# Attention maxima in pairs on 64-row halves, from a second copy of the query and key products

## What was changed

The maxima are taken from stacks of 64 rows, and two units are issued one behind the other, one on rows 0 to 63 and one on rows 64 to 127 of the array. For this the stacks lie in 64 rows, and a second pair of tensors (copies) holds the same products on the other half; it lies where a feed-forward weight comes later. Pairs come before and behind the four scores of a quad. The score product takes 66 or 128 rows, and scores have four PSUM banks; the output has one bank in place of two, and is copied out in five pieces a head. The first stage writes head 0's stacks and copies from SBUF as it goes, and the values stay in SBUF with no trip through memory. Two weights are loaded in the last head.

```diff
+VW = DK + 1
+HV = NB * VW + 3
+V_COLUMNS = H * HV + Q4 - VW
+assert (H - 1) * HV >= FB * F
+HP = P // 2
 PART_Q = (0, 0, 1, 1)
 PART_K = (0, 1, 0, 1)
-def load_stacks(sp, qk_d, h, stack, cols, loaded):
-    for quad in range(len(PART_Q)):
-        to = slice(quad * Q4, quad * Q4 + DK)
-        for st, part, row in zip(stack, (PART_Q[quad], PART_K[quad]), (h * DK, h * DK + D)):
-            sp.dma_start(st[to, cols].bitcast(F32), qk_d[part, bass.ds(row, DK), cols]).then_inc(loaded, 16)
-def project(nc, io, qk_d, v_d, ident, causal, stacks, qk_stored, v_stored, first_loaded):
+TILE_STORES = 16 * (2 + 2 * 2 * len(PART_Q))
+def tile_kept(t):
+    return (t % 2, TILE_STORES * (t // 2 + 1 + ST_CR))
+def home(h):
+    return h % 2 * HP
+def load_queries(sp, qk_d, h, st, base, cols, loaded):
+    for part in range(2):
+        one = qk_d[part, h * DK:(h + 1) * DK, cols]
+        sp.dma_start(st[base + part * Q4:base + (part + 1) * Q4, cols].bitcast(F32),
+                     one.unsqueeze(0).to_broadcast([2] + list(one.shape))).then_inc(loaded, 16)
+def load_keys(sp, qk_d, h, st, base, cols, loaded):
+    for n in range(2):
+        sp.dma_start(st[base + n * Q4:base + (n + 1) * Q4, cols].bitcast(F32),
+                     qk_d[:, D + h * DK:D + (h + 1) * DK, cols]).then_inc(loaded, 16)
...
+                    for pair, base in ((stacks[0], home(0)), (copies, home(1))):
                         for quad in range(len(PART_Q)):
-                            to = slice(quad * Q4, quad * Q4 + DK)
-                            for st, part, m in zip(stacks[0], (PART_Q[quad], PART_K[quad]), (0, KD)):
-                                sp.dma_start(st[to, S - TOK:S].bitcast(F32), (hi, lo)[part][0:DK, u, m].bitcast(F32)
-                                             ).then_inc(first_loaded[1], 16)
+                            to = slice(base + quad * DK, base + (quad + 1) * DK)
+                            for st, part, m in zip(pair, (PART_Q[quad], PART_K[quad]), (0, KD)):
+                                sp.dma_start(st[to, t * TOK:(t + 1) * TOK].bitcast(F32),
+                                             (hi, lo)[part][0:DK, u, m].bitcast(F32)).then_inc(qk_stored[u], 16)
                     for part, src in ((0, hi), (1, lo)):
-                        sp.dma_start(qk_v[part, :, :, bass.ds(t * TOK, TOK)],
+                        sp.dma_start(qk_v[part, :, :, t * TOK:(t + 1) * TOK],
                                      src[:, u].bitcast(F32)).then_inc(qk_stored[u], 16)
-                    hold(sp, v_done, t * VP + VP + V_CR, passed)
-                    sp.dma_start(v_d[:, :, bass.ds(t * CB, CB), :].rearrange("h p c e -> p h c e"),
-                                 vst[:]).then_inc(v_stored, 16)
...
-M_ROW = 3 * Q4 + DK
-K_MAX = 3 * Q4 + DK
+M_ROW = (HP, 0)
+K_ROWS = (HP + 2, P)
...
-PSUM_SCORES, N_SCORES = 0, 3
-PSUM_SIDE, N_SIDE = 3, 3
-PSUM_OUT = 6
+PSUM_SCORES, N_SCORES = 0, 4
+PSUM_SIDE, N_SIDE = 4, 3
+PSUM_BITS = 6
+PSUM_OUT = 7
...
+def upper(unit):
+    return all(sb_ >= NB // 2 and t0 >= S // 2 for sb_, t0, _, _ in unit)
 def side_plan():
     low = max_units(1)
-    rest = ([("max", 0, u) for u in low[HEAD_START:]] + [("max", 1, u) for u in max_units(0)]
-            + [("max", 1, u) for u in low[:HEAD_START]])
-    full = CB * (NQ - CB) - 1
-    plan = [(n if n < full else full + (n - full) * (TILES - full) // (len(rest) - full), unit)
-            for n, unit in enumerate(rest)]
-    done = [max(at for at, u in plan if u[1] == ahead and half_of(u) == half) for ahead, half in ((0, 1), (1, 0))]
-    plan.append((done[0] + 2 * CB, ("turn", 0, 1)))
-    plan.append((done[1] + 2 * CB, ("turn", 1, 0)))
-    plan.sort(key=lambda x: x[0])
+    high = sorted(max_units(0), key=lambda unit: not upper(unit))
+    row = ([("max", 0, u) for u in low[HEAD_START:]] + [("max", 1, u) for u in high]
+           + [("max", 1, u) for u in low[:HEAD_START]])
+    plan = [(SLOTS[n // 2], n % 2, unit) for n, unit in enumerate(row)]
+    done = [max(at for at, _, u in plan if u[1] == ahead and half_of(u) == half) for ahead, half in ((0, 1), (1, 0))]
+    plan.append((done[0] + 4, 2, ("turn", 0, 1)))
+    plan.append((done[1] + 4, 2, ("turn", 1, 0)))
+    plan.sort(key=lambda x: x[:2])
     return plan
+def last_tile(unit):
+    return max(piece[0] for piece in unit) // CB
+SLOTS = list(range(2 * (NQ - CB))) + list(range(2 * (NQ - CB), 2 * NQ, 2))
...
                 def head(h, u):
-                    if not is_last(h):
-                        if is_first(h):
-                            for odd in range(2):
-                                sp.wait_ge(qk_stored[odd], 32 * (NT // 2 + ST_CR))
-                        else:
-                            hold(sp, scores_made, h * TILES, passed)
-                        load_stacks(sp, qk_d, h + 1, stacks[1 - u], slice(0, S), stack_loaded)
-                        if not is_first(h):
-                            hold(sp, values_made, h * NQ, passed)
-                        load_v(h + 1, 1 - u)
-                    if not is_first(h):
-                        store(h - 1, 1, range(CB), 2)
-                    for n, (_, (kind, ahead, half)) in enumerate(SIDE):
-                        if kind != "turn" or not unit_kept(SIDE[n][1], h):
-                            continue
-                        load_rows((u + ahead) % 2, half, side_index(h, n))
-                        if is_first(h) and ahead == 0:
-                            load_ffn()
-                    if not is_last(h):
-                        store(h, 0, range(CB), 1)
+                    own, following = [n for n, x in enumerate(SIDE) if x[-1][0] == "turn"]
+                    if h == 0:
+                        for t in (NT - 2, NT - 1):
+                            odd, count = tile_kept(t)
+                            sp.wait_ge(qk_stored[odd], count)
+                        for at in (1, 0):
+                            load_stack(1, at)
+                            load_copies(1, at)
+                    elif h < H - 1:
+                        hold(sp, scores_made, h * TILES, passed)
+                        load_stack(h + 1, 0)
+                    else:
+                        hold(sp, values_made, h * NQ, passed)
+                        load_weight("h2")
+                    if h > 0:
+                        store(h - 1, 1, range(CB), CB + 1)
+                    load_rows(h, 1, side_index(h, own))
+                    if h == 0:
+                        load_ffn()
+                    if h < H - 2:
+                        for at in (1, 0):
+                            sp.wait_ge(copies_loaded[1 - at], (h + 1) * 16 * LOADS)
+                            load_copies(h + 2, at)
+                    if h == H - 1:
+                        load_weight("h1")
+                    else:
+                        store(h, 0, range(CB), CB)
+                        load_rows(h + 1, 0, side_index(h, following))
+                        if h < H - 2:
+                            load_stack(h + 2, 1)
...
+                            if c == CB // 2:
+                                if g == 1 and h > 0:
+                                    copy_out(h - 1, 1, slice(0, P), NQ)
+                                for turned in range(CB):
+                                    if g == CB * (NT - turned) + 1:
+                                        copy_out(h, 0, slice(turned * Q4, (turned + 1) * Q4), g - 1)
                             nc.scalar.activation(probs[:, n % N_PROBS, c0:TOK],
                                                  ps[:, PSUM_SCORES + n % N_SCORES, c0:TOK],
                                                  ACT.Exp, scale=SCALE).then_inc(probs_made, 1)
-                        if g == 1 and not is_first(h):
-                            copy_out(h - 1, 1, slice(0, P), NQ)
-                        if g == CB * (NT - CB + 1) + 1 and is_last(h):
-                            copy_out(h, 0, slice(P - Q4, P), g - 1)
-                        if g == LATER_QUADS + 1:
-                            copy_out(h, 0, slice(0, P - Q4 if is_last(h) else P), g - 1)
...
-                def make(unit, bank, h, u, index, free):
+                def side(unit, group, h, index):
                     kind, ahead, what = unit
-                    wait(pe, side_used, free)
+                    bank = side_bank(index)
+                    wait(pe, side_used, index - (N_SIDE - 1))
                     if kind == "max":
-                        q_st, k_st = stacks[(u + ahead) % 2]
+                        q_st, k_st = stacks[(h + ahead) % 2] if group == (h + ahead) % 2 else copies
+                        rows = slice(group * HP, (group + 1) * HP)
                         for sb_, t0, w, col in what:
-                            mm = nc.tensor.matmul(ps[:, bank, col:col + w], q_st[0:K_MAX, sb_ * P:(sb_ + 1) * P],
-                                                  k_st[0:K_MAX, t0:t0 + w], start=True, stop=True)
```

(140 more changed lines are left out.)

65 lines of the change are left out of this document (30 added, 35 removed).

## What the kernel has to compute

```python
# x [1, 4096, 256], 16 heads of 16, all float32
h = layernorm(x)
q, k, v = split_heads(h @ w_q + b_q), split_heads(h @ w_k + b_k), split_heads(h @ w_v + b_v)
scores = where(causal, -inf, einsum('bhsd,bhtd->bhst', q, k) / 4)
attn = einsum('bhst,bhtd->bhsd', softmax(scores), v)
x = x + layernorm(merge_heads(attn) @ w_o + b_o)
# feed-forward: ternary weights, width 1024, scale per output
h = layernorm(x)
h = silu(lin(h, w1)) * lin(h, w2)
h = gelu(lin(gelu(lin(h, h1)), h2))          # exact gelu
out = x + layernorm(lin(h, w3))
```

## Baseline

| | before |
|---|---|
| time, median of 3 | 2613.77 us |
| profiled execution | 2612.31 us, span 2610.6 us |
| mean granted TensorE clock | 0.98 |
| first score product of head 0 starts | 200.7 us |
| last values product ends | 1905.9 us |
| TensorE (PE) busy | 2525.7 us, 97% |
| VectorE (DVE) busy | 1925.5 us, 74% |
| ScalarE (ACT) busy | 1410.8 us, 54% |
| GpSimd (POOL) busy | 170.7 us, 7% |

### Profiler output for the unedited kernel

One profiled execution on the slowest core, in us unless ns is written; L12 is line 12 of the kernel. 1 busy time (PEld: TensorE's weight loads), 2 busy tenths in 40 slices (PEclk: granted clock), 3 DMA queues, 4 the chain that ended last, 5 costly groups with the idle time before them and its releaser, 6 DMA issues. The chain is left out here.

```text
span 2610.6 us, 37937 instructions
## 1 busy us (share of the span) xinstructions
PE 2525.7 (97%) x12866; PEld 1535.4 (59%) x12866; DVE 1925.5 (74%) x4321; ACT 1410.8 (54%) x2729; POOL 170.7 (7%) x524
## 2 busy tenths in 40 slices
PE   6799999999999999999999999999979999999998
PEld 3445555555555555555555555555358888888887
DVE  7598887888878888788887888887554666567553
ACT  1206666666666666666666666666733333324331
POOL 3000100101001010010100100101000000000000
PEclk9959999999999999999999999999989999999999
DMA  5977303033030230311303213030000100011000
GB/s 179 267 237 221 49 11 46 3 44 45 1 46 9 38 46 1 46 19 28 46 1 46 28 19 46 1 46 6 18 29 25 33 26 16 25 33 32 9 1 17
DMA packets 60919, 120.07 MB, mean 46 GB/s; under 512 B 10000, under 2 KB 41232, under 8 KB 57872
## 3 DMA queue, kind: packets, MB, share of 16 engines
q1 hardware_dynamic: 60736, 117.72, 21.5%
HBM read 83.09 MB, written 45.35 MB: 49 GB/s over the span
## 5 line engine op out<-in xcount | busy, mean ns | idle before, releaser
L655 DVE TENSOR_REDUCE a_part_max<-ps 128x1 f32<-128x512 f32 (+3 forms) x2176 | 1277.4, 638 | 301.2 <-PE ps L735 296.4
L622 ACT ACTIVATE a_probs<-ps 128x512 f32<-128x512 f32 (+3 forms) x2304 | 1128.3, 564 | 632.2 <-PE ps L777 628.9
L777 PE MATMUL ps<-q_stack,k_stack 128*128 128x512 f32 (+3 forms) x2304 | 922.1, 411 | 7.6 <-ACT a_probs L622 5.8
L735 PE MATMUL ps<-k_stack,q_stack 112*128 112x512 f32 (+3 forms) x2304 | 864.5, 399 | 25.5 <-DMA k_stack<-qk_parts 23.6
L777 PEld LDWEIGHTS ps<-q_stack,k_stack 128*128 128x128 f32 x2304 | 428.3, 189 | 556.6 <-ACT a_probs L622 469.8
L758 PE MATMUL ps<-a_probs,a_v 128*32 128x512 f32 (+3 forms) x4608 | 592.7, 569 | 0.0
L735 PEld LDWEIGHTS ps<-k_stack,q_stack 112*128 112x128 f32 x2304 | 445.3, 195 | 143.1 <-DVE a_part_max L655 28.4
L1158 PE MATMUL ps<-q_stack,ffn_h 128*128 128x512 f32 x1024 | 400.7, 391 | 0.0
L1158 PE MATMUL ps<-k_stack,ffn_h 128*128 128x512 f32 x1024 | 398.7, 389 | 0.0
L599 POOL TENSOR_SCALAR_AFFINE_SELECT a_probs<-a_probs 128x128 f32<-128x128 f32 x512 | 148.3, 295 | 1730.0 <-ACT a_probs L622 1726.7
L1158 PEld LDWEIGHTS ps<-q_stack,ffn_h 128*128 128x128 f32 x1024 | 192.2, 188 | 40.0
(11 more groups left out here) (83 smaller groups left out, 1126.7 us busy)
## 6 DMA issues: line engine op xcount, KB each, us to landing
q_stack<-qk_parts SPq DMA_DIRECT2D x60, 256.0 KB, 10.7
k_stack<-qk_parts SPq DMA_DIRECT2D x60, 256.0 KB, 12.4
qk_parts<-p_hi SPq DMA_DIRECT2D x8, 1024.0 KB, 4.2
qk_parts<-p_lo SPq DMA_DIRECT2D x8, 1024.0 KB, 6.6
v_rows<-p_vst SPq DMA_DIRECT2D x8, 1024.0 KB, 7.8
a_v<-v_rows SPq DMA_DIRECT2D x16, 512.0 KB, 18.4
ffn_h<-raw_h SPq DMA_DIRECT2D x2, 4096.0 KB, 22.3
p_xin<-in_x SPq DMA_DIRECT2D x8, 512.0 KB, 8.2
```

Of the source, the lines that this page charges most:

```text
L622: nc.scalar.activation(probs[:, n % N_PROBS, c0:TOK], ps[:, PSUM_SCORES + n % N_SCORES, c0:TOK], ACT.Exp, scale=SCALE).then_inc(probs_made, 1)
L655: last = nc.vector.tensor_reduce(part_max[:, sb_, t0 // TOK:t0 // TOK + 1], ps[:, bank, col:col + w - on], AX.X, ALU.max)
L735: mm = nc.tensor.matmul(ps[:, bank, col:col + w], q_st[0:K_MAX, sb_ * P:(sb_ + 1) * P], k_st[0:K_MAX, t0:t0 + w], start=True, stop=True)
L777: nc.tensor.matmul(ps[:, PSUM_SCORES + n % N_SCORES, c0:TOK], k_st[:, kb * P:(kb + 1) * P], q_st[:, j * TOK + c0:(j + 1) * TOK], start=Tru ...
```

## Expected

TensorE was taken to bound a head, with no slack. From 2614 us, 140 for the heads and 25 for the start were subtracted, giving about 2449; the forecast was 2445 us, range 2375 to 2530.

## Timing with the edit

The kernel now needs 3.8% more time.

The changed kernel takes 2720.18 us (median of four, 2699.34 to 2740.2) against 2613.87 us: a ratio of 1.0381, with a 95% interval of 1.0318 to 1.0445. It is slower. Its times spread far more than those of the kernel before (2612.2 to 2614.16 us), and they rise as the mean granted TensorE clock falls: 2699.34 us at 0.947, 2714.31 at 0.943, 2726.04 at 0.941, 2740.2 at 0.936. The ratio leaves out the last of these, the slowest. The profile is that of the quickest.

A forecast was written before the change was run, and what follows sets the result against it.

The forecast's parts named there:

- The pairs and the order around them: Attention heads: a head falls from about 106 to 97 us, saving 140 us over 15.5 head equivalents.
- Pairs overlap: Maximum products on separate 64-row halves: expected to work together, removing about 17 us a head.
- What a change of shape costs: Attention heads: more changes of array shape add about 4 us a head, with 0.1 us seen at each.
- The single output bank: Attention heads: values wait for a ScalarE copy five times a head, adding about 3 us.
- Ahead of head 0: Before the first head's scores: keeping products and values in SBUF should save about 25 us.
- The rival: Attention heads: pairs do not overlap, about 7 us a head added, about 2700 us; chance of slower 0.07.
- the term of the pairs: Attention heads: maxima are half of 70 us of products at 0.233 us each; pairing removes about 17 us.

## Afterwards

### Why the prediction was wrong

It said 2445 us, with 2375 to 2530, and the kernel takes 2720.18 us, where the one before takes 2613.87. The main cause of the slowdown is the granted clock. The changed kernel ran its attention stage at half clock (1.2 in place of 2.4 GHz) for 173 us, where the kernel before did so for 3.3, and that is about 64 of the 87 us by which the two profiled executions differ: 33 us in head 0, 31 in later heads. Another 14.5 are waits for loads in head 0. The clock was taken to stay as it was, and no term of the sum stood for it or for those waits.

The main cause of the missing gain is another one. The pairs and the order around them were to save 140 us; at full clock the heads together take 4.5 us more than before (108.0 us for 106.7, and a shorter last head), because what the pairs save by overlap goes again into changes of array shape. Set against the forecast, that is 145 us, the clock 64, the part ahead of head 0 30 and the waits in head 0 14.5.

- **The clock.** It was given no term. It stayed down with fewer rows of the array at work. With the maxima as single products on the full array, in the same order, with the same waits, it rose 0.5 to 7.1 us after the maxima went from 66 to 128 rows in each of the even heads 2 to 14, and in odd heads, whose scores take 128 rows, half clock came to 3.4 us at most. With both maxima of a pair on one 64-row half, even heads, with scores on 66 rows, ran at half clock nearly throughout (head 6: 208.6 us) and the kernel took 3563.39 us. Rows are not all: in the kernel before, with its maxima on 64 rows and its scores on 128, the clock fell with TensorE busy throughout, where the odd heads of the run just named, on the same numbers of rows but with fewer changes of shape, held full clock for most of their time. The changed kernel has 66-row scores in its even heads; half of its half clock is head 0's, where it stood from before the first maxima on and fell once more within a 9.3 us wait, and in the others it begins within 2.2 us of the head start, behind 1.0 to 1.4 us of idle TensorE. Heads 1, 3, 6, 7, 10 and 11 had the same idle time and no fall. Of the 85.3 us of half clock behind head 0, 68.3 lie in even heads, but the odd heads 5, 9, 13 and 15 have spells of 3.4 to 6.8 us as well. So the rows are shown to hold the clock down with the maxima on the full array, by the step from 66 to 128; in the changed kernel every fall in the attention stage follows a wait, and how much is owed to the wait and how much to the rows was not separated. The Trainium skill, "TensorE: Matmul & The Clock Gate", section "What's actually happening", says that a hardware block sets the clock from how busy the array has been. The trace agrees only if busy is not read as this profile's busy share: 34.10 of 34.10 us were busy at half clock.
- **Pairs overlap.** This step was right. The two records of a pair start 3 ns apart, and with the pair on one half a head at full clock takes 120.9 us in place of 108.0, so overlap is worth 12.9 us, where about 17 were forecast. The Trainium skill, "TensorE: Matmul & The Clock Gate", section "The mechanism" of its part on packing, has row tiles overlap with about 4 ns between their starts; the trace agrees.
- **What a change of shape costs.** This term was mis-sized. It was put at 4 us a head, from the 0.1 us seen at the change to the values. Going from a product on 66 rows or more to a 64-row one, or back, costs 0.19 us, 0.09 in the step across the change and 0.10 in the step behind it; 112 rows beside 128, and 66 beside 128, cost nothing (0.23 us). The profile before showed both parts: its eight products of a quad take 2.06 us from the first start to the values, where eight times 0.233 is 1.86. The pairs bring 66 more changes a head, 12.5 us at 0.19 (an estimate from the counts of one head), and 6.6 even at the 0.1 that was read. The measurement: alternating them in the kernel before moved the spacing from 0.235 to 0.43 us, and head 5 from 106.7 to 149.7 us. In the changed kernel each quad has a pair to score step of 0.425 us for 0.234, a score to pair step of 0.326 for 0.237, a pair to values step of 0.428 for 0.322, and the first score to score step after a pair is longer too (0.339 us for 0.234 with the maxima on the full array). The new order with the maxima on the full array takes 109.3 us a head (106.7 in the old order, without its waits); on one half 120.9; on two halves 108.0. So 64-row products cost 11.6 us a head and the overlap gives back 12.9: the pairs are worth 1.3 us a head, not 13. The Trainium skill, "TensorEngine Tiling (Array Packing)", section "Key Properties", says that changing the tiling mode drains the engine. The trace agrees: the load unit is idle for 0.24 us ahead of the score's weight load, which before lay under the running product.
- **The single output bank.** It was given 3 us a head and measured 3.0: five waits for the ScalarE copy in head 6.
- **The start of a head.** No term stood for the copy of the negated maxima, which now comes behind eight stores and leaves TensorE idle for 1.0 to 1.4 us (2.4 us of waits charged to head 6 and its end).
- **The loads in head 0.** No term stood for them either. Head 1's stacks and copies are now sixteen loads, issued from 203.6 to 258.4 us, and TensorE waited 5.2 and 9.3 us for them; in the kernel before it was busy for 107.25 of head 0's 107.30 us.
- **Ahead of head 0.** A gain of 25 us was expected from not fetching the products back; head 0 began at 205.5 us, 4.9 later. The fetch did go. But the last projection product ended at 124.6 us, 7.4 us later than before, with 27.5 us of VectorE waits for input tiles (4.8 before), whose loads now share the queue with 18 stores a tile. Then TensorE stood idle for 12.7 us, by the records for VectorE's clearing of the maxima, the first step of the next stage; that came at 137.0 us, when the queue had issued the last of the last tile's 18 stores, some 0.6 us each (the last at 135.9). The first maxima began at 137.3 us, where they had begun at 132.6, behind the fetch. The stretch behind it was full of VectorE work at half clock in both kernels, as the prediction said.
- **The rival.** The slower case was priced at about 2700 us, on the ground that pairs would not overlap. The number is close by luck, and the ground wrong: they do overlap.

The mistake in the term of the pairs is that a spacing was read among products of one shape and carried to neighbours of another: 0.235 us is what a product costs with no change of shape in its step or in the step before.

### What to carry to other kernels

Count the changes of array shape before counting the tiles that share the array: here one costs 0.19 us, as much as most of a 512-column product, and a pair between two changes gained 12.9 us a head and cost 11.6. Longer runs of pairs between changes should gain more, which no run here tried. Be wary of dense products on few rows: a product on 66 rows and one on 128, 62 of them zeros, took the same time at full clock (0.23 us from score to score), but the clock stayed at half beside the first and rose behind the second. That suggests filling up with zero rows, which was not tried on the changed kernel. When a tensor is written in many small pieces, count the queue's time to issue them, here 0.6 us each and 18 a tile. When the spread between runs grows with a change, look at the granted clock of each head or stage before any wait.

### What the runs showed of the hardware that was not expected

- A change of array shape is paid in two places. Behind a change the next step takes 0.337 us and not 0.235, even between two products of one shape: two maxima on one 64-row half behind a score, two full-array maxima behind the values, two scores behind a pair. A step that crosses a change takes 0.326, and one that does both 0.43.
- Only the 64-row products cost a change beside the full array: 112 rows beside 128, and 66 beside 128, follow each other at 0.23 us.
- The clock did not follow the busy share: in the kernel before with its maxima on 64 rows TensorE was busy for all of head 7's 258.8 us, at 0.50, and for all of head 5's 149.7 us, at 1.00. It fell there with no idle time before.
- With the maxima on the full array the clock rose behind the step from 66 to 128 rows in seven of seven heads, though 62 of the 128 rows are zeros.
- A head at half clock took 208.6 us where one at full clock took 120.9 (factor 1.73), and 258.8 us for 149.7 (1.73), not twice: in the former, a score to score step went from 0.236 us to 0.427 and one from a maximum to a score from 0.324 to 0.555. In the changed kernel a pair to its score took 0.72 us at half clock and 0.425 at full.
